# Attention: the turned maxima in the scores' ring of banks, and scores two blocks ahead of the values

**Profile.** One profiled execution on the slowest core, in us unless ns is written; L12 is line 12 of the kernel. 1 busy time (PEld: TensorE's weight loads), 2 busy tenths in 40 slices (PEclk: granted clock), 3 DMA queues, 4 the chain that ended last, 5 costly groups with the idle time before them and its releaser, 6 DMA issues. The chain is left out here.

```text
span 2759.8 us, 47593 instructions
## 1 busy us (share of the span) xinstructions
PE 2535.7 (92%) x14606; PEld 1570.7 (57%) x14606; DVE 1741.7 (63%) x3522; ACT 1567.5 (57%) x2211; POOL 207.3 (8%) x302
## 2 busy tenths in 40 slices
PE   7999999989889898998989999998988999999998
PEld 4557863333333333333333333788887888888886
DVE  3556577878788787787878886477763343234342
ACT  3335615756666666665757777766664444344442
POOL 4220000000000000000000003000000000000000
PEclk9999977999999999999999999999999999999999
DMA  4558861110111110111101111211104000000000
GB/s 164 206 206 284 283 243 57 62 58 9 58 62 62 59 55 12 62 62 59 61 10 58 62 61 32 74 53 46 53 31 161 23 23 8 15 23 23 23 15 8
DMA packets 105069, 201.78 MB, mean 73 GB/s; under 512 B 10338, under 2 KB 56674, under 8 KB 96482
## 3 DMA queue, kind: packets, MB, share of 16 engines
q1 hardware_dynamic: 104868, 199.31, 20.8%
HBM read 114.84 MB, written 83.90 MB: 72 GB/s over the span
## 5 line engine op out<-in xcount | busy, mean ns | idle before, releaser
L1424 ACT ACTIVATE probs<-ps 128x1024 f32<-128x1024 f32 (+3 forms) x960 | 856.1, 937 | 378.0 <-PE ps L1078 377.5
L1764 DVE TENSOR_REDUCE cmax<-ps 128x1 f32<-128x512 f32 (+4 forms) x1408 | 729.8, 570 | 185.2 <-PE ps L1053 162.8
L1053 PE MATMUL ps<-k_stack,q_stack 64*128 64x512 f32 (+4 forms) x1920 | 603.7, 434 | 110.6 <-DVE cmax L1764 63.9
L1053 PEld LDWEIGHTS ps<-k_stack,q_stack 64*128 64x128 f32 x1920 | 286.2, 192 | 479.3 <-DVE cmax L1764 309.1
L1095 PE MATMUL ps<-probs,v_aug 128*32 128x512 f32 (+3 forms) x3840 | 484.4, 577 | 1.4 <-POOL probs L855 1.1
L1078 PE MATMUL ps<-q_stack,k_stack 64*128 64x512 f32 (+2 forms) x1920 | 402.6, 425 | 27.4 <-issue 20.5
L1761 DVE CUSTOM_DVE_ANT_0 masked<-ps,mask_qk 128x512 bf16<-128x512 f32 x512 | 332.0, 685 | 82.8 <-PE ps L1053 82.8
L1078 PEld LDWEIGHTS ps<-q_stack,k_stack 64*128 64x128 f32 x1920 | 186.5, 190 | 231.2 <-ACT probs L1424 167.3
L1235 PE MATMUL ps<-a_hi,ffw_rest 128*128 128x512 f32 x640 | 252.0, 394 | 0.3 <-PEq L1262 0.3
L1235 PE MATMUL ps<-a_lo,ffw_rest 128*128 128x512 f32 x640 | 249.1, 389 | 0.0
L1589 ACT ACTIVATE full<-ps,cols 128x512 f32<-128x512 f32 x128 | 88.3, 690 | 281.5 <-PE ps L1235 281.5
(11 more groups left out here) (224 smaller groups left out, 3110.5 us busy)
## 6 DMA issues: line engine op xcount, KB each, us to landing
k_stack<-k_hi SPq DMA_DIRECT2D x32, 544.0 KB
v_aug<-v_aug SPq DMA_DIRECT2D x16, 1088.0 KB
ffw_in<-ffw SPq DMA_DIRECT2D x8, 1408.0 KB, 8.7
ffw_hi<-ffw_hi_st SPq DMA_DIRECT2D x8, 1408.0 KB, 4.8
ffw_lo<-ffw_lo_st SPq DMA_DIRECT2D x8, 1408.0 KB, 5.7
k_stack<-k_lo SPq DMA_DIRECT2D x16, 544.0 KB
v_aug<-vx_st SPq DMA_DIRECT2D x32, 256.0 KB, 3.4
v_aug<-vm_st SPq DMA_DIRECT2D x32, 256.0 KB, 3.8
```

The costliest lines, as they stand in the source:

```text
L1053: nc.tensor.matmul(chunk_ps[(ti, m)][:, 0:w], q_stack[par][rows, hl // 2, q0:q0 + P], k_stack[par][rows, hl // 2, first:first + w], start= ...
L1424: nc.scalar.activation(probs[:, n % NP_SLOTS, :, first:TILE], sc_ps[n % 2][:, :, first:TILE], ACT.Exp, scale=SCALE).then_inc(exp_done, 1)
L1764: nc.vector.tensor_reduce(dst, chunk, AX.X, ALU.max).then_inc(max_taken, 1)
```

**Old kernel.**

| | us |
|---|---|
| Time, median of 3 (range) | 2758.23 (2755.54 to 2760.89) |
| Profiled execution: its own time / span | 2761.56 / 2759.8 |
| PE matmul busy in the span | 2535.7 (92%) |
| DVE busy | 1741.7 (63%) |
| ACT busy | 1567.5 (57%) |
| GpSimd busy | 207.3 (8%) |
| 800 to 900 us, a stretch of attention: PE / DVE / ACT busy | 91.42 / 83.36 / 69.44 |
| 900 to 1000 us, the same: PE / DVE / ACT busy | 87.64 / 75.30 / 64.47 |
| First and last turn (L1061) start | 406.7 and 1705.9 |

**Reference program.**

```python
tokens = jnp.concatenate([broadcast_to(P, (Bb, NPERSIST, D)), mem_tok, x], axis=1)
q, k, v = (to_heads(t) for t in jnp.split(tokens @ Wqkv_attn.T, 3, axis=-1))
scores = jnp.einsum('bhnd,bhmd->bhnm', q, k) / jnp.sqrt(jnp.float32(dh))
scores = jnp.where(causal, scores, jnp.float32(-1000000000.0))
attn = jax.nn.softmax(scores, axis=-1)
o = jnp.einsum('bhnm,bhmd->bhnd', attn, v)
...
```

**Change tried.** The turned maxima are written into a slot of the scores' ring (`nt_ps` in `sc_ps`), and `SLOTS` lists which use of that ring comes when. `MAX_CYCLE` holds the 120 chunks alone. The turn of the second half stands at the start of step 8, that of the next unit's first half at the start of step 23. Step b holds the scores of block b+2 and the values of block b. A turn waits for the exponential that last read its slot; the scores two places behind a turn wait for its copy. ACT copies the turned maxima at the start of the same steps, and computes two blocks of exponentials ahead of the loop.

```diff
+MAX_CYCLE = [(ti, m) for ti in range(HALVES) for m in range(len(MAX_CHUNKS[ti]))]
...
+AHEAD = 2
+TURN_STEP = {1: len(EXP_BLOCKS[0]) - AHEAD - 3, 0: BLOCKS_UNIT - AHEAD - 5}
+TURN_LAG = 1
...
+def score_slots():
+    slots = []
+    for b in range(BLOCKS_UNIT):
+        for ti in range(HALVES):
+            if TURN_STEP[ti] == b:
+                slots.append(("turn", 1 - ti, ti, None))
+        slots += [("scores", (b + AHEAD) // BLOCKS_UNIT, (b + AHEAD) % BLOCKS_UNIT, pair) for pair in range(GROUP // PAIR)]
+    return slots
...
 def max_schedule():
-    places = PLACES * len(BLOCK_LIST)
-    turn_at = PLACES * (len(EXP_BLOCKS[0]) - 1 - TURNED_AHEAD)
-    done = len(MAX_CYCLE) * turn_at // places
-    start = len(MAX_CYCLE) + TURN_LAG + 1 - done
+    places, n = PLACES * BLOCKS_UNIT, len(MAX_CYCLE)
+    start = n - n * (TURN_STEP[1] - TURN_LAG) // BLOCKS_UNIT
     start -= pair_cut(start)
...
     cuts = [n * i // places for i in range(places + 1)]
     cuts = [c - (0 < c < n and pair_cut(order[c][1])) for c in cuts]
...
-        nt_ps = [chunk_ps[(ti, None)] for ti in range(HALVES)]
+        nt_ps = [sc_ps[SLOT_OF[("turn", ti, None)] % 2][:, 0, :] for ti in range(HALVES)]
...
             def max_entry(cycle, par, e):
...
+                pe.wait_ge(max_taken, MAX_UNIT * cycle + e + 1)
+                take_max(par, *MAX_CYCLE[e])
...
+            def slot_free(u, i, last=False):
+                i -= 2
+                if last and i >= 0 and SLOTS[i][:3] == ("turn", 1, 0):
+                    i -= 2
+                kind, after, x, pair = SLOTS[i]
+                of = u + after - (i < 0)
+                if kind == "turn":
+                    pe.wait_ge(negT_copied, HALVES * of + x + 2)
+                else:
+                    pe.wait_ge(exp_done, EXP_UNIT * of + 2 * x + pair + 1)
...
                 for b in range(BLOCKS_UNIT):
+                    if b == TURN_STEP[1]:
+                        turn_max(u, 1)
+                    if b == TURN_STEP[0] and not last:
+                        turn_max(u, 0)
                     for pair in range(GROUP // PAIR):
-                        if b + 1 < BLOCKS_UNIT:
-                            scores(u, par, b + 1, pair)
-                        elif not last:
-                            scores(u + 1, 1 - par, 0, pair)
+                        after, x = divmod(b + AHEAD, BLOCKS_UNIT)
+                        if not (after and last):
+                            slot_free(u, SLOT_OF[("scores", x, pair)], last)
+                            scores(u + after, par ^ after, x, pair)
                         maxima(b, pair)
                     values(u, par, b)
                     maxima(b, 2)
...
             def unit(u, last, cut=False):
                 for b, (ti, s) in enumerate(BLOCK_LIST):
-                    if b + 1 < BLOCKS_UNIT:
-                        exp_block(u, b + 1)
+                    if b == TURN_STEP[1]:
+                        copy_neg(u, 1)
+                    if b == TURN_STEP[0] and not last:
+                        copy_neg(u + 1, 0)
+                    if b + AHEAD < BLOCKS_UNIT:
+                        exp_block(u, b + AHEAD)
                     elif not last:
-                        exp_block(u + 1, 0)
+                        exp_block(u + 1, b + AHEAD - BLOCKS_UNIT)
                     if s == len(EXP_BLOCKS[ti]) - 1:
                         copy_o(u, ti, b)
-                    if b == TURN_BLOCK[(0, 1)]:
-                        copy_neg(u, 1)
-                    if b == TURN_BLOCK[(1, 0)] and not last:
-                        copy_neg(u + 1, 0)
```

More of the change, by code:

```diff
@@ L188 @@
 MAX_BANKS = 3
[L192 to L203, removed]
+MAX_CYCLE = [(ti, m) for ti in range(HALVES) for m in range(len(MAX_CHUNKS[ti]))]
+assert len(MAX_CYCLE) % MAX_BANKS == 0
 BLOCK_LIST = [(ti, s) for ti in range(HALVES) for s in range(len(EXP_BLOCKS[ti]))]
@@ L209 @@
 CLEARED_UNIT = PAIR * len(CLEARED)
+AHEAD = 2
+TURN_STEP = {1: len(EXP_BLOCKS[0]) - AHEAD - 3, 0: BLOCKS_UNIT - AHEAD - 5}
+TURN_LAG = 1
 PLACES = 3
-TURNED_AHEAD = 3
+def score_slots():
[6 more added lines that the diff above has]
+    return slots
+SLOTS = score_slots()
+assert len(SLOTS) % 2 == 0
+SLOT_OF = {x[0:1] + x[2:]: i for i, x in enumerate(SLOTS)}
 def pair_cut(e):
-    entry = MAX_CYCLE[e]
-    return bool(entry and entry[2] is not None and entry[2] % 2)
+    return MAX_CYCLE[e][1] % 2 == 1
 def max_schedule():
-    places = PLACES * len(BLOCK_LIST)
-    turn_at = PLACES * (len(EXP_BLOCKS[0]) - 1 - TURNED_AHEAD)
-    done = len(MAX_CYCLE) * turn_at // places
-    start = len(MAX_CYCLE) + TURN_LAG + 1 - done
+    places, n = PLACES * BLOCKS_UNIT, len(MAX_CYCLE)
+    start = n - n * (TURN_STEP[1] - TURN_LAG) // BLOCKS_UNIT
     start -= pair_cut(start)
-    order = [(0, e) for e in range(start, len(MAX_CYCLE))] + [(1, e) for e in range(start)]
-    n = len(order)
+    order = [(0, e) for e in range(start, n)] + [(1, e) for e in range(start)]
     cuts = [n * i // places for i in range(places + 1)]
@@ L235 @@
 MAX_START, MAX_PLACES = max_schedule()
[L237 to L242, removed]
+TURN_FIRST = len(MAX_CHUNKS[0]) + 3
+assert TURN_FIRST < MAX_START
 def build(nc, xT, WqkvT, param0, PT, WaT, mix_w0, ffw0, cols0, x_tile, out_tile):
@@ L461, in build, with score_ps @@
         mx_ps = [ps[:, 4 + n, :] for n in range(MAX_BANKS)]
-        chunk_ps = {c[1:]: mx_ps[e % MAX_BANKS] for e, c in enumerate(MAX_CYCLE) if c}
-        nt_ps = [chunk_ps[(ti, None)] for ti in range(HALVES)]
+        chunk_ps = {c: mx_ps[e % MAX_BANKS] for e, c in enumerate(MAX_CYCLE)}
+        nt_ps = [sc_ps[SLOT_OF[("turn", ti, None)] % 2][:, 0, :] for ti in range(HALVES)]
         po_ps = ps[:, 7, :]
+        def score_ps(b, pair):
+            return sc_ps[SLOT_OF[("scores", b, pair)] % 2]
         N_PROJ = {"q": 2, "kx": 2, "vx": HEADS // GROUP, "km": 2, "vm": HEADS // GROUP}
@@ L851, in clear @@
                         n = 2 * b + pair
-                        pool.wait_ge(exp_done, EXP_UNIT * u + n + 1 + 2)
+                        pool.wait_ge(exp_done, EXP_UNIT * u + n + 1)
                         pool.sem_inc(diagonal_ready, 1)
@@ L1054, in take_max @@
                                  start=True, stop=True).then_inc(max_ready, 1)
+            def slot_free(u, i, last=False):
[8 more added lines that the diff above has]
+                    pe.wait_ge(exp_done, EXP_UNIT * of + 2 * x + pair + 1)
             def turn_max(u, ti):
-                half = HALVES * u + ti
+                if u is not None:
+                    slot_free(u, SLOT_OF[("turn", ti, None)])
+                half = HALVES * (0 if u is None else u + 1 - ti) + ti
                 pe.wait_ge(neg_ready, 2 * half + 2)
@@ L1062, in turn_max, with scores @@
                 mm.then_inc(negT_ready, 1)
-            def scores(u, par, b, pair):
+            def scores(of, par, b, pair):
                 ti, s = BLOCK_LIST[b]
                 k, first, _ = EXP_BLOCKS[ti][s]
-                n = 2 * b + pair
                 if s == 0 and pair == 0:
-                    pe.wait_ge(neg_stored[ti], 16 + 16 * N_NEG * (u + 1))
-                pe.wait_ge(exp_done, EXP_UNIT * u + n + 1)
+                    pe.wait_ge(neg_stored[ti], 16 + 16 * N_NEG * (of + 1))
                 at = min(first, TILE - FAST)
@@ L1075, in scores @@
                     rows = slice(HEAD_ROWS * e, HEAD_ROWS * (e + 1))
-                    dst = sc_ps[n % 2][:, e, :]
+                    dst = score_ps(b, pair)[:, e, :]
                     q0 = ti * TILE
@@ L1089, in values @@
                 else:
-                    pe.wait_ge(exp_done, EXP_UNIT * u + 2 * b + 2 + 2)
+                    pe.wait_ge(exp_done, EXP_UNIT * u + 2 * b + 2)
                 if s == 0:
@@ L1113, in maxima @@
                             max_entry(u + 1, 1 - par, e)
-                        elif MAX_CYCLE[e] == (-1, 1, None):
-                            turn_max(u, 1)
                 for b in range(BLOCKS_UNIT):
+                    if b == TURN_STEP[1]:
+                        turn_max(u, 1)
+                    if b == TURN_STEP[0] and not last:
+                        turn_max(u, 0)
                     for pair in range(GROUP // PAIR):
-                        if b + 1 < BLOCKS_UNIT:
-                            scores(u, par, b + 1, pair)
-                        elif not last:
-                            scores(u + 1, 1 - par, 0, pair)
+                        after, x = divmod(b + AHEAD, BLOCKS_UNIT)
+                        if not (after and last):
+                            slot_free(u, SLOT_OF[("scores", x, pair)], last)
+                            scores(u + after, par ^ after, x, pair)
                         maxima(b, pair)
@@ L1130, in _ @@
             for e in range(MAX_START):
[L1131 to L1134, removed]
+                max_entry(0, 0, e)
+                if e == TURN_FIRST:
+                    turn_max(None, 0)
+            for b in range(AHEAD):
```

(12 more changed lines are left out.)

**Estimate beforehand.** The prediction took DVE and PE, pacing each other over three banks, as the attention stage's limit. From 2758 us it took 48 for the order of maxima, the turns' 10 cancelling: 2710 us, 2682 to 2744 in 8 of 10 cases.

**Effect.** The edit hardly moved the run time (+0.44%).

The changed kernel takes 2770.92 us (median of 8 runs, 2764.2 to 2774.66) against 2758.19 us before (8 runs): a ratio of 1.0044, 95% interval 1.0033 to 1.0055, so some 12 us slower (9 to 15; the medians themselves lie 12.7 apart). The profiled execution took 2770.83 us, its span is 2769.1 us. 2710 us and a gain had been forecast.

The account below looks back on a forecast made before the run.

Parts of the forecast that it names:

- the limit is the ring of PE and DVE, and not ACT: Attention stage, 407 to 1750 us: DVE and PE pace each other over three banks; DVE waits 162.8 us for PE.
- DVE was to wait less for PE before its plain reductions: Attention stage: DVE spends 729.8 us in plain reductions and waits 162.8 us for PE before them.
- running two blocks ahead changes little: Scores' ring: still two slots, so score matmuls wait for the same exponential and values for one already awaited; no size given.
- every step gets two chunks right behind the values, then all scores, then two chunks: Order of maxima: 120 chunks on 90 places, none, two and two per step; 2.70 us against 2.94 with scores first.
- this wins 0.24 us on 13 of a unit's 30 steps, 48 us in all: Attention steps: some 18 of 30 had a worse order; short chunks gain less; 3 us a unit, 16 units.
- a turn in the scores' slot wins some 10 us (then taken off again): At 32 turns: 0.3 us net each, against DVE's 1.36 us idle; as much deducted for steps paced by other things.
- The rival with a copy that delays PE by 1.5 us at each of 32 turns: Scores' ring: exponentials pace steps, nothing won, turns cost some 30 us, 2788 us; slower by over 0.2% given 0.09.

**Why the prediction was wrong.**

**The main cause.** The changed kernel takes 2770.9 us, some 12 us more than before, where 48 less were forecast. The gain did not come because its fixed order puts 12 of the 16 pairs of short chunks (16 to 400 keys) of a unit right before the matmuls with the values, where they save next to nothing (with 16 keys the step takes 2.64 us, with full chunks 2.70). With all maxima moved later by one pair of chunks, so that 12 of the 16 stand right behind the values, it takes 2729.3 us, 42 us less than the changed kernel and 32 less than before. Moved one pair earlier, which puts as many behind the values (with the values' load on its own semaphore, 2768.3 us by itself), it takes 2722.0 us, 42 less than with that semaphore alone. Such differences are taken from the ratios to the kernel before, as measured beside each run.

**Why the place matters.** A unit has 30 blocks of keys, and a step runs from the start of one block's matmuls with the values to that of the next. PE computes chunks of scores for the maxima, DVE reduces them, and three banks of PSUM stand between the two: a ring. The values hold PE for 1.0 us, and what DVE does meanwhile is what stands in the banks. If the pair before the values is short, its second matmul still waits for a full chunk to leave its bank (0.47 us before a 16-key matmul), and then DVE is through with the pair in 0.25 us and idle for 1.01 us. If full chunks stand there, DVE is busy through the values, the short pair behind them costs PE no wait and DVE 0.53 us: the step falls from 2.70 to 2.00 us. The Trainium skill, "PSUM — Partial Sum Buffer", section "Engine vs sequencer instructions", says that matmuls start and complete in program order; the trace agrees, as the values begin only when the 16-key matmul ahead of them has got its bank.

**That the limit is the ring of PE and DVE, and not ACT:** right. Idle time of PE before maxima is 111.2 us in the changed kernel and 65.6 with the maxima one pair later, and the time falls by the 42 us. DVE was to wait less for PE before its plain reductions; its idle time there was 185.2 us before and is 191.7.

**That running two blocks ahead changes little:** right. With one block ahead alone put back the kernel took 2768.7 us, some 5 us less than the changed kernel by the ratios, with 1 to 9 left open.

**That every step gets two chunks right behind the values, then all scores, then two chunks, and that a step of full chunks then takes 2.70 us:** right; away from the turns and from diagonal blocks, whose values are narrower, such steps take 2.70 or 2.71 us, and the 2.94 us steps of before are gone.

**That this wins 0.24 us on 13 of a unit's 30 steps, 48 us in all:** this is the step that failed; in place of the 48 us nothing was won. The 2.94 us steps fell to 2.64 or 2.70, but the steps that were short before grew. Before, 14 of the 16 short pairs of a unit stood between the scores of the two pairs of heads (9) or behind the values (5); with the short pair between the scores a step took 2.23 us with 16 keys and 2.46 to 2.58 with 272. Full chunks have taken their place, at 2.70 us, and the steps that got the short pairs, right before values of full width, take 2.64 to 2.76. The prediction had read one step of each order, both of full chunks, and taken the difference for all orders and sizes alike, with a discount for short chunks, where the sign turns over. For blocks 13 to 29 gains and losses cancel (45.78 and 45.63 us); blocks 0 to 12, where the old order was as good for the first seven blocks, lose 0.6 us a unit (34.05 against 33.41).

**That a turn in the scores' slot wins some 10 us (then taken off again):** no gain is visible. With the turns alone put back in the maxima's ring the kernel took 2767.2 us, some 5 us less than changed by the ratios (1 to 9), so the slot wins nothing and costs a few microseconds at most. The rival with a copy that delays PE by 1.5 us at each of 32 turns did not come either: PE's waits for the copy were some 9 us of matmul idle time in all. Its own sum was off as well, as 32 times 1.5 us are 48 us and not some 30.

**What was not thought of:** the next unit's maxima now begin one step earlier and wait for its load, 8.5 us in seven waits and an eighth of 1.5 us. With the values' load on a semaphore of its own these waits are gone, and with them some 7 us of the stretches between output copies; the kernel took 2768.3 us, some 5 us less by the ratios (1 to 9).

**Where the 12 us lie.** In the two profiled executions, whose spans are 9.3 us apart, blocks 13 to 28 take 5.9 us less in all 16 units together (707.6 against 713.5) and blocks 0 to 12 take 11.0 us more (552.9 against 541.9). With the units counted from 0, all of that is in the odd ones (275.0 against 263.0; the even ones take 277.9 against 278.8), where seven of the eight waits for the load stand. So the load is the largest piece found of the loss against before, and the place of the short chunks is why no gain covers it. What is left, after this and the turn, was not taken apart further; the pieces are as small as their uncertainty.

**What to carry to other kernels.**

- When two engines hand work over through a small ring and one of them also has a long task of its own, try the largest pieces right before that task and the smallest right behind it. Here that was worth 42 us of 2771, with not an instruction more or less.
- An order made regular freezes a phase: here the short pairs stood in three kinds of places before, and 12 of 16 in the bad one afterwards. List which sizes fall on which place before costing a step by its typical case, and try the neighbouring phases.
- Price a new order from steps with small pieces too, not only from full ones.

**What the runs showed of the hardware.**

After the wait of 2.24 us for the load, PE ran on at half clock. The view by windows of the changed kernel, values after that wait and values in the same stretch before it, then two stretches behind the wait of 1.52 us and one behind a wait of 1.80 us (columns: span; busy us and instructions of PE, PEld, DVE, ACT, POOL; granted clock; DMA share; GB/s):

```profile
1384.38:1386.24 1.86, 1.86 (x9) 0.20 (x8) 0.52 (x2) 0.00 (x0) 0.00 (x0) 0.51 0.00 0
1379.76:1380.83 1.07, 1.07 (x11) 0.23 (x10) 1.07 (x3) 1.07 (x2) 0.00 (x0) 1.00 0.95 394
...
1041.53:1043.10 1.57, 1.57 (x12) 0.60 (x12) 0.97 (x5) 0.30 (x1) 0.41 (x1) 1.00 0.00 0
1043.10:1046.00 2.90, 2.76 (x12) 1.17 (x12) 1.29 (x2) 1.25 (x2) 0.00 (x0) 0.50 0.00 0
1214.03:1218.00 3.97, 3.59 (x26) 1.61 (x30) 2.05 (x6) 1.43 (x4) 0.41 (x1) 1.00 0.00 0
```

The granted clock of 0.51 is the lower of the two levels, 1.2 instead of 2.4 GHz, and the same eight matmuls took 1.93 instead of 1.06 us. The turn behind them took 1.01 us where it takes 0.60, so the wait cost more than its own length: the two steps from 1379.76 us took 4.62 + 4.97 = 9.59 us, where the same two of the odd units take 3.10 + 3.65 = 6.75 us with the values' load on its own semaphore. That is 2.84 us for a wait of 2.24. Behind the wait of 1.52 us the clock was 1.00 for another 1.57 us and then fell to 0.50, but it did not fall behind that of 1.80 us: the length of a wait alone does not tell. The Trainium skill, "TensorE: Matmul & The Clock Gate", section "HAM oscillation — how this bites in real kernels", describes a kernel whose matmuls start cold after each wait for a DMA; this trace agrees for two of the eight waits for the load, and not for the others.
